# Mask, counting row and edge-feature rests moved to PSUM, with segments of 14 tiles, in a three-layer edge-conditioned graph network

## The diff under test

The mask, the counting row it is compared with, and the rests of the edge features move into PSUM. The edge features are no longer copied to SBUF in float32: ScalarE makes the relu'd bfloat16 high part, VectorE subtracts it in place in the PSUM bank (with the relu applied in the same instruction) and makes the other parts from there; there are two such banks, and VectorE works two segments ahead instead of one. A subsegment is seven tiles, a segment two subsegments, a chunk four segments (56 tiles), a layer 28 chunks. One mask product covers seven tiles instead of two. The buffers of masked rows go from three to two, those of gathered rows from nine subsegments of six to eight of seven. Where 28 or 21 units don't fit one bank, ScalarE copies a subsegment in two instructions. The contraction gets a bank of its own. The diff, cut to its core (`BRING` takes the place of `RING` in the stages outside the edge loop, where nothing else changes):

```diff
-SUB = 6
-SUBS = 3
+SUB = 7
+SUBS = 2
 SEG = SUB * SUBS
-SEGS = 3
+SEGS = 4
 CHUNK = SEG * SEGS
 CHUNKS = -(-N_EDGES // (P * CHUNK))
 TILES = CHUNKS * CHUNK
 TROWS = -(-TILES // P)
 TPAD = TROWS * P
-RING = 3
+BRING = 3
+RING = 4
 GRING = SEGS * SUBS
+XRING = 2
...
-WINDOWS = [(0, 11, 4), (11, 20, 3), (20, CHUNKS, 2)]
+WINDOWS = [(0, 11, 4), (11, 19, 3), (19, CHUNKS, 2)]
...
+BANK_UNITS = {4: 14, 3: 11, 2: 14}
 PRODUCTS = [(0, 2), (0, 1), (0, 0), (1, 1), (1, 0), (2, 0)]
...
-        mask = sb("mask", [P, RING, SEG, WMAX], I32)
-        he32 = sb("he32", [P, RING, SEG, HID])
-        he_r = sb("he_r", [P, SEG, HID])
         hp = sb("hp", [P, RING, PARTS, SEG, K1], BF16)
...
-        work = sb("work", [P, RING * XM_W])
-        xm = work[:, :].bitcast(U32).rearrange("p (s w) -> p s w", s=RING)
+        work = sb("work", [P, max(XRING * XM_W, 4 * XW)])
+        xm = work[:, 0:XRING * XM_W].bitcast(U32).rearrange("p (s w) -> p s w", s=XRING)
...
-        he_ps = ps[:, 6:8, :].rearrange("p b c -> p (b c)").rearrange("p (a c) -> p a c", a=4)[:, 0:SUBS, :]
...
+        he_ps = [ps[:, 4, 0:SEG * HID], ps[:, 7, 0:SEG * HID]]
+        contr = ps[:, 5, :]
+        mask = ps[:, 6, 0:2 * SEG * WMAX].bitcast(I32).rearrange("p (s t w) -> p s t w", s=2, t=SEG)
+        iota_ps = ps[:, 6, 2 * SEG * WMAX:2 * SEG * WMAX + WMAX]
...
-                    def he_rest(slot):
-                        nc.vector.tensor_tensor(he_r[:, :, :], he32[:, slot, :, :], hp[:, slot, 0, :, 0:HID],
-                                                ALU.subtract).then_inc(he_r1, 1)
-                    def he_middle(slot):
-                        nc.vector.tensor_copy(hp[:, slot, 1, :, 0:HID], he_r[:, :, :]).then_inc(he_mid, 1)
-                    def he_low(slot):
-                        nc.vector.tensor_tensor(hp[:, slot, 2, :, 0:HID], he_r[:, :, :],
+                    def he_rest(slot, bank):
+                        rest = he_ps[bank].rearrange("p (t h) -> p t h", h=HID)
+                        nc.vector.scalar_tensor_tensor(rest, rest, 0.0, hp[:, slot, 0, :, 0:HID], ALU.max,
+                                                       ALU.subtract).then_inc(he_r1, 1)
+                    def he_middle(slot, bank):
+                        nc.vector.tensor_copy(hp[:, slot, 1, :, 0:HID],
+                                              he_ps[bank].rearrange("p (t h) -> p t h", h=HID)).then_inc(he_mid, 1)
+                    def he_low(slot, bank):
+                        nc.vector.tensor_tensor(hp[:, slot, 2, :, 0:HID],
+                                                he_ps[bank].rearrange("p (t h) -> p t h", h=HID),
                                                 hp[:, slot, 1, :, 0:HID], ALU.subtract).then_inc(he_split, 1)
...
-                        nc.vector.sem_inc(xm_done, SEGS * SUBS)
...
+                        nc.vector.tensor_copy(iota_ps, iota_w[:, :]).then_inc(iota_set, 1)
...
                                     nc.vector.tensor_tensor(
                                         eq[:, :, 0:w],
                                         local[:, bass.ds(i * CHUNK + s * SEG, SEG)].unsqueeze(2).to_broadcast([P, SEG, w]),
-                                        iota_w[:, 0:w].unsqueeze(1).to_broadcast([P, SEG, w]),
+                                        iota_ps[:, 0:w].unsqueeze(1).to_broadcast([P, SEG, w]),
                                         ALU.is_equal).then_inc(mask_eq, 1)
                                     dve.wait_ge(mask_eq, i * SEGS + (s + 1))
-                                    nc.vector.tensor_scalar(mask[:, s, :, 0:w], eq[:, :, 0:w], -1, None,
+                                    nc.vector.tensor_scalar(mask[:, s % 2, :, 0:w], eq[:, :, 0:w], -1, None,
                                                             ALU.mult).then_inc(mask_set, 1)
                                     dve.wait_ge(mask_set, i * SEGS + (s + 1))
                                     for q in range(SUBS):
-                                        dve.wait_ge(gathered[s * SUBS + q], i * (SUB * 16) + SUB * 16)
-                                        dve.wait_ge(units_done, i * (SEGS * SUBS) + (s * SUBS + q + 1))
+                                        n = s * SUBS + q
+                                        dve.wait_ge(gathered[n], i * (SUB * 16) + SUB * 16)
+                                        dve.wait_ge(units_done, i * GRING + (n + 1))
                                         for a in range(PARTS):
-                                            for t0 in range(0, SUB, 2):
-                                                at = (a * SUB + t0) * w * PW
-                                                last = nc.vector.tensor_tensor(
-                                                    xm[:, q, at:at + 2 * w * PW].rearrange(
-                                                        "p (t w c) -> p t w c", t=2, w=w),
-                                                    xg[:, s * SUBS + q, t0:t0 + 2, a * PW:(a + 1) * PW].unsqueeze(
-                                                        2).to_broadcast([P, 2, w, PW]),
-                                                    mask[:, s, q * SUB + t0:q * SUB + t0 + 2, 0:w].bitcast(
-                                                        U32).unsqueeze(3).to_broadcast([P, 2, w, PW]),
-                                                    ALU.bitwise_and)
+                                            last = nc.vector.tensor_tensor(
+                                                xm[:, n % XRING, a * SUB * w * PW:(a + 1) * SUB * w * PW].rearrange(
+                                                    "p (t w c) -> p t w c", t=SUB, w=w),
+                                                xg[:, n, :, a * PW:(a + 1) * PW].unsqueeze(2).to_broadcast([P, SUB, w, PW]),
+                                                mask[:, s % 2, q * SUB:(q + 1) * SUB, 0:w].bitcast(U32).unsqueeze(
+                                                    3).to_broadcast([P, SUB, w, PW]),
+                                                ALU.bitwise_and)
                                         last.then_inc(xm_done, 1)
-                                        if q == 0:
-                                            dve.wait_ge(he_act, i * SEGS + (s + 2))
-                                            he_rest((s + 1) % RING)
-                                        elif q == 1:
-                                            dve.wait_ge(he_r1, i * SEGS + (s + 2))
-                                            he_middle((s + 1) % RING)
-                                        else:
-                                            dve.wait_ge(he_mid, i * SEGS + (s + 2))
-                                            he_low((s + 1) % RING)
+                                    dve.wait_ge(he_act, i * SEGS + (s + 3))
+                                    he_rest((s + 2) % RING, s % 2)
+                                    dve.wait_ge(he_r1, i * SEGS + (s + 3))
+                                    he_middle((s + 2) % RING, s % 2)
+                                    dve.wait_ge(he_mid, i * SEGS + (s + 3))
+                                    he_low((s + 2) % RING, s % 2)
                         nc.vector.tensor_copy(g0_band[:, :], g0[:, :])
                         nc.vector.drain()
                         next_windows()
...
                             pe.wait_ge(ea_in[n], 16)
-                            if n:
-                                pe.wait_ge(he_act, n)
-                            he_products(n)
+                            he_products(n, n)
                         for first, end, ng in WINDOWS:
+                            per = BANK_UNITS[ng]
                             with pe.Fori(first, end) as i:
                                 for s in range(SEGS):
-                                    pe.wait_ge(ea_in[(s + 2) % RING], i * 16 + (16 if s == 0 else 32))
-                                    pe.wait_ge(he_act, i * SEGS + (s + 2))
-                                    if s == 0:
-                                        pe.wait_ge(r_done, i + 1)
-                                    he_products((s + 2) % RING)
+                                    pe.wait_ge(ea_in[(s + 2) % RING], i * 16 + (16 if s < 2 else 32))
+                                    pe.wait_ge(he_act, i * SEGS + (s + 1))
                                     pe.wait_ge(he_split, i * SEGS + (s + 1))
+                                    he_products((s + 2) % RING, s % 2)
                                     for q in range(SUBS):
-                                        pe.wait_ge(xm_done, i * (SEGS * SUBS) + (s * SUBS + q + 10))
...
-                    def he_high(slot):
-                        he = he_ps[:, :, 0:SUB * HID]
-                        nc.scalar.activation(he32[:, slot, :, :].rearrange("p (a t) h -> p a (t h)", a=SUBS), he, ACT.Relu)
-                        for a in range(SUBS):
-                            last = nc.scalar.activation(hp[:, slot, 0, a * SUB:(a + 1) * SUB, 0:HID],
```

(130 more changed lines are left out.)

30 lines of the change are left out of this document (13 added, 17 removed).

## What the kernel has to compute

```python
def _nnconv(x, src, dst, edge_attr, w1, b1, w2, b2, root_w, root_b):
    h = jax.nn.relu(edge_attr @ w1 + b1)
    w_e = (h @ w2 + b2).reshape(-1, HID, HID)          # HID = 32
    msg = jnp.einsum('eh,eho->eo', x[src], w_e)
    agg = jax.ops.segment_sum(msg, dst, num_segments=N_NODES)
    cnt = jax.ops.segment_sum(jnp.ones((msg.shape[0], 1), x.dtype), dst, num_segments=N_NODES)
    agg = agg / jnp.maximum(cnt, 1.0)
    return agg + x @ root_w + root_b
```

## Where the time went without the edit

| | us |
|---|---|
| device time, median of 3 runs (6445.89 to 6452.12) | 6449.21 |
| the profiled execution's own time | 6462.91 |
| its span | 6461.1 |
| GpSimd busy | 4712.5 (73%) |
| VectorE busy | 4288.2 (66%) |
| TensorE busy, products (weight loads 3797.5, overlapping) | 3999.6 (62%) |
| ScalarE busy | 1721.1 (27%) |

### Its profile

One profiled execution on the slowest core, in us unless ns is written; L12 is line 12 of the kernel. 1 busy time (PEld: TensorE's weight loads), 2 busy tenths in 40 slices (PEclk: granted clock), 3 DMA queues, 4 the chain that ended last, 5 costly groups with the idle time before them and its releaser, 6 DMA issues. The chain is left out here.

```text
span 6461.1 us, 215973 instructions
## 1 busy us (share of the span) xinstructions
PE 3999.6 (62%) x94692; PEld 3797.5 (59%) x94692; DVE 4288.2 (66%) x8696; ACT 1721.1 (27%) x2121; POOL 4712.5 (73%) x4713
## 2 busy tenths in 40 slices
PE   3777775555544577776665554457777756554545
PEld 2777765555444477776555554447777756554444
DVE  6888876665444588887666544448888766654444
ACT  2333322222221233232222222223333322221222
POOL 3777777777777477777777777747777777777773
PEclk7888887676665778887777666567888767765667
DMA  2111111111111111111111111111111111111111
GB/s 61 29 29 29 29 28 27 26 27 27 26 26 26 44 29 29 30 29 28 26 28 27 26 26 26 26 44 29 29 29 29 28 27 26 28 27 26 26 26 40
DMA packets 228233, 191.06 MB, mean 30 GB/s; under 512 B 118915, under 2 KB 225958, under 8 KB 226726
## 3 DMA queue, kind: packets, MB, share of 16 engines
q0 software_dynamic: 150336, 115.76, 11.0%
q1 hardware_dynamic: 77158, 63.37, 3.5%
HBM read 172.40 MB, written 6.39 MB: 28 GB/s over the span
## 5 line engine op out<-in xcount | busy, mean ns | idle before, releaser
L601 POOL DMA_INDIRECT xg<-node_table,idx x4698 | 4689.0, 998 | 1468.9 <-issue 1466.8
L654 DVE TENSOR_TENSOR work<-xg,mask 128x512 uint32<-128x512 uint32 (+2 forms) x7047 | 3490.0, 567 | 1986.0 <-DMA xg<-node_table,idx 1847.0
L716 PE MATMUL ps<-hp,work 128*128 128x33 bf16 x86508 | 2487.9, 186 | 2047.3 <-DVE work L654 1942.7
L716 PEld LDWEIGHTS ps<-hp,work 128*128 128x128 bf16 x86508 | 2410.1, 102 | 2168.4 <-issue 2095.9
L760 ACT COPY mk<-ps 128x792 f32<-128x792 f32 (+2 forms) x783 | 1278.3, 1633 | 3252.7 <-PE ps L716 3208.7
L728 PE MATMUL ps<-mk,w 128*128 128x216 f32 (+2 forms) x5742 | 1021.0, 348 | 156.4 <-ACT mk L760 156.4
L728 PEld LDWEIGHTS ps<-mk,w 128*128 128x128 f32 x5742 | 991.6, 222 | 173.1 <-issue 165.6
L679 PE MATMUL ps<-w,ea 97*128 97x192 f32 x1602 | 410.7, 404 | 127.3 <-ACT msg_t L766 53.0
L679 PEld LDWEIGHTS ps<-w,ea 97*128 97x128 f32 x1602 | 324.3, 234 | 153.1 <-ACT msg_t L766 72.7
L766 ACT COPY msg_t<-ps 128x216 f32 (+2 forms) x87 | 25.9, 297 | 1042.8 <-PE ps L728 1042.8
L734 ACT ACTIVATE he<-ps 128x576 f32<-128x576 f32 x267 | 184.2, 690 | 254.6 <-PE ps L679 254.3
(11 more groups left out here) (107 smaller groups left out, 399.5 us busy)
## 6 DMA issues: line engine op xcount, KB each, us to landing
xg<-node_table,idx POOLq DMA_INDIRECT x4698, 2.4
ea<-ea_t SPq DMA_DIRECT2D x267, 144.0 KB
w<-w_b SPq DMA_DIRECT2D x3, 2112.0 KB, 12.2
idx<-src_t SPq DMA_DIRECT2D x262, 9.0 KB, 3.6
node_table<-mk SPq DMA_DIRECT2D x9, 384.0 KB, 2.6
work<-x_rows SPq DMA_DIRECT2D x2, 1664.0 KB, 6.8
local<-local_of_edge SPq DMA_DIRECT2D x4, 832.0 KB, 4.4
out_rows<-mk SPq DMA_DIRECT2D x1, 1664.0 KB, 5.4
```

The lines of the kernel that those rows point to most:

```text
L601: nc.gpsimd.indirect_dma_start(out=xg[:, s * SUBS + q, t, :], out_offset=None, in_=table, in_offset=bass.IndirectOffsetOnAxis(ap=idx[:, s, ...
L654: last = nc.vector.tensor_tensor(xm[:, q, at:at + 2 * w * PW].rearrange("p (t w c) -> p t w c", t=2, w=w), xg[:, s * SUBS + q, t0:t0 + 2, ...
L716: last = nc.tensor.matmul(ps[:, 2 * q + t // 3, u * K1:(u + 1) * K1], xb[:, a, t * ng + g, :], hp[:, s, b, q * SUB + t, :], start=n == 0, ...
```

## A guess before measuring

The prediction took GpSimd's gathers, one a tile, to bound the edge stage. From 6449 us it took 245 us for gathers no longer lengthened and gave back 11 us, making 6215 us, range 6185 to 6300 us.

## On the chip

Run time went down by 3.5%.

| | before | after |
|---|---|---|
| device time, median of 4 runs each (us) | 6447.55 (6445.58 to 6452.12) | 6220.28 (6219.79 to 6220.53) |
| ratio of after to before | | 0.9645, 95% interval 0.9632 to 0.9657 |
| profiled execution's own time, span (us) | 6462.91, 6461.1 | 6220.53, 6218.7 |
| GpSimd busy (us), gathers | 4712.5, 4698 | 4463.1, 4704 |
| VectorE busy (us), instructions | 4288.2, 8696 | 4060.3, 4052 |

A forecast was written before the change was run, and what follows sets the result against it.

The forecast's parts named there:

- GpSimd sets the pace, with one gather a tile, 84 us of each layer being gathers that VectorE lengthens: Edge stage: a layer's 1566 gathers take 2041.6 us, undisturbed 1958 us; removing the lengthening saves 245 us over three layers.
- The engines contend for access to SBUF, and an operand in PSUM removes it: VectorE work in the edge loop against GpSimd's gathers: an unproven reading of why gathers take 998 ns instead of 950.
- With four groups little is won, as there are fewer product buffers: Four-group stretch: already 119 gathers in 150 us; product buffers fall from three to two, so TensorE and VectorE overlap less.
- Longer products pay for what is lost with four groups: Mask products on VectorE: longer ones save overhead per instruction, which should pay for the lost overlap; no separate size given.
- Reading PSUM costs little: VectorE operations in the loop: 1.34 ns an element reading PSUM, beside 1.25 ns in the earlier series of products.
- 11 us given back for reading PSUM and for stalls that remain: Whole kernel: 11 us added back after the 245 us saving, making 6215 us.
- The way to a slower kernel: Gathers beside products 3.5 times longer: stalls grow from 48 to 168 ns, 564 us more, 7013 us; slower given chance 0.08.

## Afterwards

### Why the prediction was right, and which of its terms were not

The main cause of the measured 227 us is that VectorE's mask products no longer hold up GpSimd's gathers once the mask lies in PSUM: with the mask alone put back into SBUF, and all else of the change kept, the kernel took 7179 us instead of 6220 us, and the mean gather 1148 ns instead of 944 ns. Those products were longer than the ones before; with products cut to pieces of two, two and three tiles, in otherwise equal kernels, the mask in SBUF meant 6704 us and 1046 ns, the mask in PSUM 6222 us and 944 ns. In the trace of the kernel before, 227 of the 254 us by which its gathers exceeded 944 ns belong to gathers that met a mask product; the rest belongs to those that met the subtractions, the cast, the comparison and the making of the mask.

Point by point:

- *GpSimd sets the pace, with one gather a tile, 84 us of each layer being gathers that VectorE lengthens.* Right. The first layer's gathers went from 2041.6 us to 1959.6 us, a period of 1.25 us, as the undisturbed gathers of before had shown; the forecast was 1960 us. The mean gather fell from 998 to 944 ns, and the idle time ahead of the gathers did not change (1469 and 1472 us in all, nearly all its own issue).
- *The engines contend for access to SBUF, and an operand in PSUM removes it.* This was a reading, called unproven. The runs show that the operand's place decides: putting the mask back costs 959 us with products of seven tiles and 482 us with products in pieces of two, two and three tiles; putting the rests of the edge features and the counting row back costs 41 us. Of 2438 gathers that met a product after the change none was lengthened (took over 964 ns), of 1863 with the mask back in SBUF and products of seven tiles 1598. The page "SBUF — State Buffer" of the Trainium skill, section "Who interferes with whom", says that a VectorE instruction with two SBUF inputs contends with a GpSimd instruction that reads SBUF. These counts agree with it. That it is access to SBUF which the two engines share is not shown beyond that, nor what in the gather needs it.
- *With four groups little is won, as there are fewer product buffers.* The little gain is right: 121 gathers instead of 119 in 150 us. The reason given is not what the traces show. With four groups two products took 2 x 603 = 1206 ns, within the gather's 1250 ns, and the gathers already ran in step with them: of 1223 gathers that ended within such series 146 were lengthened. With three groups three products took 3 x 469 = 1407 ns, and 519 of the 746 gathers that ended within their series were lengthened. VectorE did wait longer for TensorE after the change (80 + 147 + 3 us, 113 + 19 us before), as fewer buffers would have it, but GpSimd waited only 3.3 us in all for masked rows to free a gather buffer.
- *Longer products pay for what is lost with four groups.* They save VectorE time (4060 us busy, 4315 us with products in pieces), but off the path: with products in pieces and the mask in PSUM the kernel took 6222 us, no different from 6220 us. This term was worth nothing.
- *Reading PSUM costs little.* Right: 2016 ns with the mask in PSUM, 2022 ns with it in SBUF, for 1792 elements.
- *11 us given back for reading PSUM and for stalls that remain.* Too much, and that 6215 us came within 5 us of the measured 6220 us is partly luck. By spans of the profiled executions, 3 x 82 = 246 us less for gathers became 242 us less in all, so some 4 us were given back. By medians the gain was 227 us, not the forecast 234 us: the profiled execution of before, from which the 2041.6 us were read, took 6462.91 us, 13.7 us more than the median that the saving was taken from. The sum had no term for that, and the two errors partly cancelled.
- *The way to a slower kernel: stalls that grow with the length of the product, wherever the mask lies, to 7013 us.* The first half is real for these long products and stronger than priced: with the mask in SBUF, products of seven tiles lengthened the mean gather by 204 ns instead of the 168 ns put down, and the kernel took 7179 us. It did not come about because the mask's place does decide.

### What to carry to other kernels

Where GpSimd's gathers set the pace, look in the trace at how long an undisturbed gather takes and at the mean; the difference (here 944 and 998 ns) is what another engine costs it, and bounds the gain. Then see which VectorE instructions run beside the long ones, and move one operand of theirs into a free PSUM bank: it cost the product nothing here. Merging VectorE instructions while both operands stay in SBUF made it worse here (a mean gather of 1148 ns with seven tiles a product, 998 ns with two), since a gather waits for the whole instruction.

### What the runs showed of the hardware

- A held-up gather goes on when the VectorE instruction under way is over, not when a share of it is. With the mask back in SBUF and products of 1792 elements, 1.93 us apart, lengthened gathers ended 817 ns after a product's recorded end (median; 813 to 820 ns for nine in ten), however long they had waited; since a product's recorded end lies some 83 ns past the point from which the next one goes on, the gather had about 900 of its 944 ns left. By this estimate it is held within its first 50 ns or so. The section "Who interferes with whom" of the page "SBUF — State Buffer" of the Trainium skill says of a VectorE instruction in a two-port mode that who issues first has the shared ports for the whole instruction and the other blocks fully. The gathers beside products with two inputs in SBUF show the same for the whole rest of the product.
- The product is held up too, though briefly. In the kernel before, a 512-element product at whose start a gather began (44 ns ahead to 30 ns behind) took 723 ns, and the next followed after 647 ns; the others took 679 ns and 602 ns (medians). So it gave way for some 45 ns, not for the gather's 944 ns. With the mask in PSUM and products of the same size both kinds took 680 ns. Two products beside one gather, 602 + 647 ns, make up just the gather's 1250 ns, and that fits their running in step.
- So the cost goes by how the product's period fits the gather's, and not by the product's length alone, as read from the traces and not tried by itself: 2 x 603 ns fits in 1250 ns and costs little; with 3 x 469 = 1407 and 4 x 335 = 1340 ns the gathers that ended in such a series took a median of 1098 and 1031 ns, and in series of products 1.93 us apart 1629 ns. Cutting products into unequal pieces took the mean from the 998 ns of before to 1046 ns.
- A cast with its one source in SBUF and its target in SBUF also holds gathers (93 of 159), and is quicker: 410 ns for 448 elements, against 627 ns from PSUM. The page "VectorE: DVE Perf Modes" of the Trainium skill, section "Mode 2×_2P — use both read ports for one tensor", says that an operation with one source may take both read ports where all lies in SBUF; the two durations and the held gathers agree. Here the slower cast from PSUM was the better one: the gathers that met the quicker cast lost 14 us, and the time that it saved VectorE was off the path.
